# A graph network's first layer: two banks for each of two sums, a shared bank for two small products, one-hots one block earlier

**Profile.** The page is one execution under the profiler, slowest core; times in us unless marked ns, Lnnn a source line. Parts: engine busy times, 40 slices in busy tenths (PEclk is TensorE's granted clock), DMA queues, the critical chain, the costliest instruction groups (busy, mean ns, idle before and its releaser), DMA issues. The chain is left out here.

```text
span 2924.4 us, 55429 instructions
## 1 busy us (share of the span) xinstructions
PE 2519.6 (86%) x17601; PEld 2030.7 (69%) x17602; DVE 1456.9 (50%) x3341; ACT 820.4 (28%) x1647; POOL 504.1 (17%) x450
## 2 busy tenths in 40 slices
PE   2778798899988999979999997599999964999997
PEld 1445687877778777869999997356555642666665
DVE  5554677666677666621111111566666642444443
ACT  1443444444444444400000000122222212333332
POOL 3221000000000000000000000002222223666664
PEclk9989899999999999989999998799899976999999
DMA  4333111111111111123332232712221210444433
GB/s 157 101 101 83 41 55 65 60 65 65 54 65 64 62 65 57 63 74 102 102 100 92 99 102 68 264 27 63 63 63 51 61 54 16 63 65 65 64 63 47
DMA packets 168118, 218.74 MB, mean 75 GB/s; under 512 B 30773, under 2 KB 145597, under 8 KB 167559
## 3 DMA queue, kind: packets, MB, share of 16 engines
q1 hardware_dynamic: 140068, 176.12, 18.4%
q0 software_dynamic: 28000, 42.03, 7.3%
HBM read 123.48 MB, written 94.62 MB: 75 GB/s over the span
## 5 line engine op out<-in xcount | busy, mean ns | idle before, releaser
L836 PE MATMUL ph<-yh,counts 128*128 128x258 f16 x2401 | 584.8, 280 | 46.3 <-issue 45.2
L837 PE MATMUL pl<-yl,counts 128*128 128x256 f16 x2401 | 568.2, 273 | 0.0
L1060 PE MATMUL h_ph<-y2h,whole 128*128 128x256 f16 x2401 | 527.0, 273 | 8.0 <-DMA whole<-adj 8.0
L1061 PE MATMUL h_pl<-y2l,whole 128*128 128x256 f16 x2401 | 526.9, 273 | 0.0
L889 ACT ACTIVATE counts<-pc 128x392 fp8e4<-128x392 f32 x784 | 388.5, 497 | 416.6 <-PE pc L826 416.5
L836 PEld LDWEIGHTS ph<-yh,counts 128*128 128x128 fp8e4 x2401 | 349.7, 146 | 52.8 <-issue 52.5
L837 PEld LDWEIGHTS pl<-yl,counts 128*128 128x128 fp8e4 x2401 | 366.4, 153 | 0.5 <-issue 0.3
L1060 PEld LDWEIGHTS h_ph<-y2h,whole 128*128 128x128 fp8e4 x2401 | 349.5, 146 | 8.7 <-issue 8.0
L1061 PEld LDWEIGHTS h_pl<-y2l,whole 128*128 128x128 fp8e4 x2401 | 350.1, 146 | 0.6
L826 PE MATMUL pc<-hot_key,hot_lo 128*128 128x98 f16 x3136 | 272.4, 209 | 57.0 <-DVE hot_key L932 54.3
L826 PEld LDWEIGHTS pc<-hot_key,hot_lo 128*128 128x128 f16 x3136 | 217.5, 99 | 122.7 <-issue 65.4
(11 more groups left out here) (299 smaller groups left out, 3452.4 us busy)
## 6 DMA issues: line engine op xcount, KB each, us to landing
adj<-counts SPq DMA_DIRECT2D x49, 784.0 KB, 3.3
whole<-adj SPq DMA_DIRECT2D x49, 784.0 KB, 4.5
we<-in_ffn_W SPq DMA_DIRECT2D x16, 512.0 KB, 9.5
xb<-in_x SPq DMA_DIRECT2D x7, 896.0 KB, 5.9
acc<-xr SPq DMA_DIRECT2D x7, 896.0 KB, 8.6
xnt<-xnt_sb SPq DMA_DIRECT2D x14, 448.0 KB, 4.2
xt<-xnt SPq DMA_DIRECT2D x49, 128.0 KB, 2.0
acc_in<-acc SPq DMA_DIRECT2D x49, 128.0 KB, 2.0
```

The source lines that it names most:

```text
L836: nc.tensor.matmul(ph[:, 0:D + 2], counts[b][:, :, hi], yh[:, hi, :], start=(hi == 0), stop=(hi == TILES - 1))
L837: last = nc.tensor.matmul(pl[:, 0:D], counts[b][:, :, hi], yl[:, hi, :], start=(hi == 0), stop=(hi == TILES - 1))
L1060: nc.tensor.matmul(ph[b][:, 0:D], whole[b][:, :, h], y2h[:, h, :], start=(h == 0), stop=(h == TILES - 1))
L1061: last = nc.tensor.matmul(pl[b][:, 0:D], whole[b][:, :, h], y2l[:, h, :], start=(h == 0), stop=(h == TILES - 1))
```

**Starting point.**

| what | value |
|---|---|
| time, median of 3 runs | 2925.98 us |
| profiled execution: its own time, its span | 2926.04 us, 2924.4 us |
| TensorE busy, whole span | 2519.6 us (86%) |
| VectorE busy, whole span | 1456.9 us (50%) |
| ScalarE busy, whole span | 820.4 us (28%) |
| first layer's sums, first to last start of `ph` | 328.0 to 1259.8 us |
| of 500 to 700 us: TensorE, VectorE, ScalarE busy | 180.19, 142.82, 88.83 us |
| granted TensorE clock, 500 to 1262 us | 1.00 |
| mean of one `hot_lo` / `hot_key` one-hot instruction | 1219 / 967 ns |

**Reference program.**

```
agg = segment_sum(xn[src], dst) / maximum(count(dst), 1)
h   = relu(agg @ W1_l + b1 + xn @ W1_r)
out = segment_sum(h[src], dst) / maximum(count(dst), 1) @ W2_l + b2 + h @ W2_r
```

**Patch.**

`ph` and `pl` become two banks each, and tile t uses the pair of its parity `b`; `g_bankfree` starts one higher, so that the sums of tile t wait for the emptying of tile t-2, not of tile t-1. The root product `pr` and the turned rows `ptr` become the two halves of one bank, and `root` waits in addition until ScalarE has copied the turned rows of the previous tile (`g_ht`). In VectorE's step, `head` moves from behind one-hot block 0 to behind block 1, `tail` and `look` from behind block 1 to behind block 2.

```diff
--- before.py
+++ after.py
@@ -744,7 +744,9 @@
     ones = sb("g_ones", [P, 1], F32)
     ps = lambda n: mem.enter_context(nc.psum_tensor(n, [P, 512], F32))
     pc = [ps(f"pc{i}") for i in range(BANKS)]
-    ph, pl, pr, ptr, py2 = ps("ph"), ps("pl"), ps("pr"), ps("ptr"), ps("py2")
+    ph, pl = [ps(f"ph{i}") for i in range(2)], [ps(f"pl{i}") for i in range(2)]
+    turned_root, py2 = ps("turned_root"), ps("py2")
+    pr, ptr = turned_root[:, 0:D], turned_root[:, D:2 * D]
 
     c_hot = sem("c_hot")
     c_group = sem("c_group")
@@ -759,7 +761,7 @@
     g_fault, g_sum = sem("g_fault"), sem("g_sum")
 
     SUMS, TURN, ROOT, PROJECT = 0, 6, 7, 10
-    HEAD, LOOK = 1, 2
+    HEAD, LOOK = 2, 3
     sums_of = [range(TILES * i // (GROUPS - SUMS), TILES * (i + 1) // (GROUPS - SUMS)) for i in range(GROUPS - SUMS)]
 
     def over_tiles(eng, step):
@@ -833,8 +835,8 @@
                     pe.wait_ge(g_bankfree, t + 1)
                     pe.sem_inc(keep["turn"], 1)
                 for hi in sums_of[part]:
-                    nc.tensor.matmul(ph[:, 0:D + 2], counts[b][:, :, hi], yh[:, hi, :], start=(hi == 0), stop=(hi == TILES - 1))
-                    last = nc.tensor.matmul(pl[:, 0:D], counts[b][:, :, hi], yl[:, hi, :],
+                    nc.tensor.matmul(ph[b][:, 0:D + 2], counts[b][:, :, hi], yh[:, hi, :], start=(hi == 0), stop=(hi == TILES - 1))
+                    last = nc.tensor.matmul(pl[b][:, 0:D], counts[b][:, :, hi], yl[:, hi, :],
                                             start=(hi == 0), stop=(hi == TILES - 1))
                 if part == len(sums_of) - 1:
                     last.then_inc(g_summed, 1)
@@ -847,6 +849,8 @@
 
             def root(t):
                 pe.wait_ge(g_xt, t * 16 + 16)
+                if not isinstance(t, int) or t > 0:
+                    pe.wait_ge(g_ht, t)
                 for k in range(KD):
                     last = nc.tensor.matmul(pr[:, 0:D], xt[:, k, :], w1r[:, k, :], start=(k == 0), stop=(k == KD - 1))
                 last.then_inc(g_root, 1)
@@ -920,7 +924,7 @@
 
         @block.vector
         def _(dve):
-            for s in (g_bankfree, g_accfree, g_y2free):
+            for s in (g_bankfree, g_bankfree, g_accfree, g_y2free):
                 dve.sem_inc(s, 1)
             nc.vector.memset(ones[:], 1.0).then_inc(g_fault, 1)
             nc.vector.memset(seen[:], 0).then_inc(g_seen, 1)
@@ -942,11 +946,11 @@
                 nc.vector.tensor_tensor(seen[:], seen[:], counts_flat[b][:].bitcast(I32),
                                         ALU.bitwise_or).then_inc(g_seen, 1)
 
-            def head(t):
+            def head(t, b):
                 dve.wait_ge(g_summed, t + 2)
-                nc.vector.tensor_copy(total[:], ph[:, 0:D + 2]).then_inc(g_step, 1)
+                nc.vector.tensor_copy(total[:], ph[b][:, 0:D + 2]).then_inc(g_step, 1)
                 dve.wait_ge(g_step, t * 8 + 1)
-                nc.vector.scalar_tensor_tensor(total[:, 0:D], pl[:, 0:D], 1.0 / LO_SCALE, total[:, 0:D], ALU.mult, ALU.add)\
+                nc.vector.scalar_tensor_tensor(total[:, 0:D], pl[b][:, 0:D], 1.0 / LO_SCALE, total[:, 0:D], ALU.mult, ALU.add)\
                   .then_inc(g_step, 1)
                 nc.vector.tensor_scalar(rsum[:, 0:1], total[:, D:D + 1], CSCALE, 1.0, ALU.mult, ALU.max).then_inc(g_step, 1)
                 dve.wait_ge(g_step, t * 8 + 3)
@@ -981,7 +985,7 @@
             def step(t, b, first=False, last=False):
                 for k in range(BLOCKS):
                     if k == HEAD and not first:
-                        head(t - 1)
+                        head(t - 1, 1 - b)
                     if k == LOOK:
                         if not isinstance(t, int) or t >= 2:
                             tail(t - 2)
@@ -992,7 +996,7 @@
                 onehots(0, k, first=True)
             over_tiles(dve, step)
             tail(TILES - 2)
-            head(TILES - 1)
+            head(TILES - 1, 0)
             tail(TILES - 1)
 
             dve.wait_ge(g_seen, TILES + 1)
```

**Predicted.** TensorE sets the first layer's pace, stopping for sum banks and one-hots: 88 us drawn plus 22 us hidden gives 110 us at most; less root-wait and leftover allowances, 2926 less about 102 gives 2824 us, range 2810 to 2850.

**After the run.** Change in run time: -3.8%.

The changed kernel takes 2813.96 us (median of 4 runs, 2810.08 to 2816.4) against 2926.2 us of the kernel before in the same comparison: a ratio of 0.9619, 95% interval 0.9597 to 0.9642, 112 us less.

What follows compares the result with a forecast made beforehand.

Steps and rivals of the forecast that it cites:

- two kinds of waits: First layer, TensorE: 45.2 us waiting for emptied sum banks and 43.1 us for one-hots; both should go, 88 us.
- What the drawn waits hide: First layer, TensorE: each of 140 waits costs 0.16 us more than drawn, adding 22 us.
- The term that was mis-sized: First layer: root product waiting for ScalarE's copy, 0.1 us a tile, 5 us, and a few more for leftover waits.
- VectorE's slack: First layer: VectorE idles 5.12 us a tile before the emptying, loses 2 of its 5 idle us, keeps the rest.
- The slower case: First layer: denser stream halves the clock for ten tiles, 170 us lost against 110 gained, about 2986 us; slower: 0.03.

**Why the prediction was right.**

The kernel became faster, 2813.96 us against 2926.2, because TensorE no longer stops in the first layer: a tile takes 16.79 us instead of 19.19, and in a stretch of 200 us inside the layer TensorE is busy for 200.00 us instead of 180.19. Making one block of one-hots ahead of the emptying took the time to 2867.58 us by itself; the second pair of sum banks was worth the rest, and nothing without that new order. The forecast was 2824 us, with a range of 2810 to 2850.

**What binds.** The prediction read TensorE as the pace of the layer, with two kinds of waits: at a tile's start for the single pair of sum banks (45.2 us), and twice more for one-hots that VectorE makes behind the emptying of the banks (43.1 us). Both went; TensorE's waits up to the layer's last sums came to 0.8 us after the change.

**What the drawn waits hide.** It added 22 us to the 88 us of drawn waits, 0.16 us for each of 140, because a matmul is drawn 0.27 us long and the next one starts 0.11 us later. That held. In the kernel before, a group with a drawn wait of 0.56 us starts 0.72 us late by the starts of the matmuls. With VectorE's new order alone the kernel took 2867.58 us, 58 us less, for drawn one-hot waits of 43.1 us; the banks on top of that took the tile from 17.93 to 16.79 us, 1.14 us for a drawn wait of 0.96.

**The term that was mis-sized.** For the root product's new wait on the shared bank, and for leftover waits, the prediction took off 8 us. The shared bank alone measured 2923.42 us beside 2925.6, a ratio of 0.9998 (0.9984 to 1.0012): the copy that the root waits for ends 0.17 us before the root's first weights load, with or without the shared bank. The leftover waits are 0.8 us. So the whole 110 us came: the measured gain is 112 us, by the ratio's interval 105 to 118, and the 2 us between them are not resolved. The Trainium skill, PSUM — Partial Sum Buffer, section "Summary: rules for kernel authors", asks for a different bank, with a semaphore guard by bank, where PSUM is read while matmuls run. The root's added wait is such a guard; here it was met in time and cost nothing measurable.

**What it did not say: the two parts are not two savings.** Counting 45 us for the banks and 43 us for the one-hots gave the right sum, but not the worth of either part. With the banks alone, VectorE's order left as it was, the kernel took 2927.27 us, a ratio of 1.0009 (0.9998 to 1.002): nothing. VectorE starts the emptying when the previous tile's sums end, and block 1 of the one-hots is ready 5.0 us after that start, whether or not TensorE has been waiting. With the wait for the banks gone, TensorE came to its fifth group of count products earlier and waited there 1.71 us instead of 0.56; that group began 5.1 us after the start of the emptying in both kernels. The order alone was worth 58 us; the banks were worth 54 us (2867.58 less 2813.96, the shared bank included) only once the one-hots were early. The Trainium skill, Perfetto Trace Analysis, section "Matmul Optimizations", advises using all eight PSUM banks. The kernel with the banks alone uses all eight and gained nothing; here the advice paid only with the new order.

**VectorE's slack.** The prediction let VectorE lose 2 of its 5.12 idle us a tile; it lost 2.41 and keeps 2.71. Block 2 of the one-hots was to be ready about 5 us into a tile and TensorE's ninth group to begin near 8 us; from the tile's first products at 1000.33 they came after 5.2 and 8.0 us. `tail` and `look` take 3.05 us of VectorE in the kernel before (1000.82 to 1003.87). Had they stayed ahead of block 2, it would by estimate have been ready after 8.2 us, 0.2 us too late; that they had to move is argued from these numbers and was not run.

**The slower case.** A fall of the granted clock under the denser stream did not come: it stands at 1.00 in the layer after, the 2.4 GHz level, with TensorE's records leaving no gap from 330 to 1148 us.

**What to carry to other kernels.**

A wait is worth what the next wait on the same chain leaves of it: before giving a producer and a consumer a second buffer, follow the other engine's chain from the same event, and see when its next product comes. If it comes too late anyway, the wait only moves; move the work that needs nothing from that event ahead of it first, into the idle time that stands there. And count a wait of a pipelined engine by the starts of its instructions rather than by the drawn gap, which here left out 0.16 to 0.18 us of each.

**What the runs showed that was not expected.**

A semaphore wait of TensorE that is already met when TensorE comes to it cost nothing measurable: with 48 of them added, on the shared bank, the kernel took 2923.42 us beside 2925.6, a ratio of 0.9998 (0.9984 to 1.0012); the upper end would be 3.5 us, some 0.07 us for each wait. And a second bank for each sum, which takes away a drawn wait of 45.2 us, was worth nothing by itself (2927.27 us, a ratio of 1.0009), because the wait came back in full at the next place where TensorE needs VectorE.
